# Second routing moved into the tail of the second attention

### What does this kernel compute?

```python
x = x + jnp.tanh(g_xattn[1]) * _L1_xattn_ref(_layernorm(x), ctx_768, ...)   # 8 batches x 512 tokens, D = 512
x = x + jnp.tanh(g_ffn[1]) * _L1_ffn_ref(_layernorm(x), gate_w, w1, w2, w3)

def _L1_ffn_ref(hidden_states, gate_w, w1, w2, w3):
    x = hidden_states.reshape(-1, D)
    scores = jax.nn.softmax(x @ gate_w.T, axis=-1)
    top_scores, sel = jax.lax.top_k(scores, K)               # K = 2 of E = 8
    sel_flat, scores_flat = sel.T.reshape(-1), top_scores.T.reshape(-1)
    order = jnp.argsort(sel_flat, stable=True)
    tok_sorted = order % N
    counts = jnp.bincount(sel_flat, length=E)
    y = _grouped_swiglu(x[tok_sorted], counts, w1, w2, w3)
    out = jnp.zeros((N, D), x.dtype).at[tok_sorted].add(y * scores_flat[order][:, None])
    return out.reshape(hidden_states.shape)
```

### What was edited?

`route_top2` and `route` are gone. Their work stands inside the second attention's block, in two parts: the columns of the first seven batches (56 assignments) in the last body but one, those of the eighth batch (8 assignments) behind the last body. Positions are counted per expert, a slot has a key of expert and chunk, `slots` lists the key of each slot, and `tokens` compares eight assignments' keys with the list in one instruction. GpSimd makes the 64 token one-hots; the products of the inversion are single-pass (fp32r). In the second experts, the pick of the weights (`weigh`) leaves `norm`, and a tile's gather waits for the pick of the tile before.

```diff
     def fetch(self, pool, t):
+        if self.gated and not t.first:
+            pool.wait_ge(self.picked, t.j)
+            pool.nop(nofuse=True)
...
     def norm(self, dve, t):
...
-        if self.gated:
-            for m in range(t.rm):
-                dve.wait_ge(self.p_in[m], before[m] * 16 + 16)
-            dve.tensor_tensor(self.pick[:, :, :], self.prow[:, :, :], ...).then_inc(self.picked, 1)
...
+    def weigh(self, dve, t):
+        for m in range(t.rm):
+            dve.wait_ge(self.p_in[m], t.j * 16 + 16)
+        dve.tensor_tensor(self.pick[:, :, :], self.prow[:, :, :], ...).then_inc(self.picked, 1)
...
                 for p in range(split, lead):
                     x.split_low(dve, FIRST, p)
+                if not done_x:
+                    x.weigh(dve, FIRST)
...
+SOON, LAST = QT * (B - 1), QT
+NS = 2 * SOON
+HOTS = 8
 def attention1(nc, k, ins):
...
             def _(pool):
...
+                def place(a0, a1):
+                    pool.wait_ge(made, N_MADE)
+                    pool.nop(nofuse=True)
+                    pool.wait_ge(row_made, 1 if a0 == 0 else 2)
+                    for a in range(a0, a1):
+                        pool.tensor_scalar(tokhot[:, a, :], k.iota_p[:, :], row[:, a:a + 1], tk[:, a:a + 1],
+                                           ALU.is_equal, ALU.mult).then_inc(tok_made, 1)
...
+                    if n == B:
+                        tables()
                     for s in range(STEPS1):
+                        if (n, s) == (B, 7):
+                            place(0, NS)
                         if s in NORM3_AT and 0 <= n - 1 < B:
                             root3(n - 1, NORM3_AT[s])
...
+                place(NS, NA1)
             @block.tensor
...
+                        if (n, s) == (B, 4):
+                            pe.wait_ge(hot_made, 1)
+                            nc.tensor.matmul(pm.rearrange("p (e a) -> p e a", e=E), tri1[:, :], oh[:, :, 0:NS], start=True, stop=True)
+                            nc.tensor.matmul(tot.rearrange("p (e a) -> p e a", e=E), ones[:, :], oh[:, :, 0:NS], start=True, stop=True)\
+                                .then_inc(counted, 1)
+                pe.wait_ge(hot_made, 2)
...
+                for g in range(NA1 // HOTS):
+                    pe.wait_ge(tok_made, HOTS * (g + 1))
+                    pe.wait_ge(slot_made, g + 1)
+                    for q in range(HOTS):
+                        a = HOTS * g + q
+                        mm = nc.tensor.matmul(inv, tokhot[:, a, :], H[:, g % 3, q, :], start=(a == 0), stop=(a == NA1 - 1))
+                    mm.then_inc(slot_used, 1)
             @block.vector
...
+                def top_two(a, z, o):
...
+                def places(a, z):
+                    n, second = z - a, a > 0
...
+                    dve.wait_ge(counted, 1 + second)
+                    then(dve.tensor_tensor_scan(inc_, con_, tot_, 0.0, ALU.mult, ALU.add))
+                    then(dve.tensor_tensor(flat, inc_, pm_, ALU.add))
...
+                    then(dve.tensor_copy(row[:, a:z], w_i[:, a:z]))
+                    dve.sem_inc(row_made, 1)
...
+                def slots():
...
+                def tokens():
+                    for g in range(NA1 // HOTS):
+                        if g >= 3:
+                            dve.wait_ge(slot_used, g - 2)
+                        dve.tensor_tensor(H[:, g % 3, :, :], ids.unsqueeze(1).to_broadcast([P, HOTS, CH1 + 1]),
+                                          key[:, HOTS * g:HOTS * g + HOTS].unsqueeze(2).to_broadcast([P, HOTS, CH1 + 1]), ALU.is_equal)\
+                            .then_inc(slot_made, 1)
...
+                        if (n, s) == (B, 1):
+                            top_two(0, SOON, 0)
+                        if (n, s) == (B, 4):
+                            places(0, NS)
+                top_two(SOON, NT, NS)
+                places(NS, NA1)
+                slots()
+                tokens()
...
         attention1(nc, k, ins)
-        route_top2(nc, k)
```

More of the change, by code:

```diff
@@ L946, in attention0 @@
     return sems, r_stored
[L949 to L1047, removed]
@@ L1050, in route_top2 @@
[L1050 to L1088, removed]
-                    hot = oh[:, :, c * NT:c * NT + NT].rearrange("p e t -> p t e")
-                    rk = rank[:, :].unsqueeze(1).to_broadcast([P, NT, E])
-                    then(dve.tensor_reduce(t, pr[:, :, :], AX.X, ALU.max))
-                    then(dve.tensor_tensor(cand[:, :, :], pr[:, :, :], wide(t), ALU.is_equal))
-                    then(dve.tensor_tensor(cand[:, :, :], cand[:, :, :], rk, ALU.mult))
-                    then(dve.tensor_reduce(c1[:, :], cand[:, :, :], AX.X, ALU.max))
-                    then(dve.tensor_tensor(cand[:, :, :], rk, wide(c1[:, :]), ALU.is_equal))
-                    then(dve.tensor_copy(hot, cand[:, :, :]))
-                    if c == 0:
-                        then(dve.scalar_tensor_tensor(pr[:, :, :], cand[:, :, :], -2.0, pr[:, :, :], ALU.mult, ALU.add))
-            @block.sync
-            def _(sp):
-                sp.wait_ge(shared, 1)
-                sp.dma_start(k.share[0:NTOK, :].rearrange("(t p) e -> p t e", p=P), part[:, :, :]).then_inc(stored, 16)
-                sp.wait_ge(stored, 16)
-        route(nc, k, "r1_", oh[:, :, :], k.idx1[:, :], k.te1[:, :], k.te1_hot[:, :, :])
@@ L1314, in norm @@
             dve.bn_stats(self.bst[:, m, :], self.X[:, m, :]).then_inc(self.stepped.sem, t.rby)
-        if self.gated:
-            for m in range(t.rm):
-                dve.wait_ge(self.p_in[m], before[m] * 16 + 16)
-            dve.tensor_tensor(self.pick[:, :, :], self.prow[:, :, :], self.k.te1_hot[:, ds(t.j, 1), :].to_broadcast([P, MT, E]), ALU.mult)\
-                .then_inc(self.picked, 1)
-            dve.wait_ge(self.picked, t.j + 1)
-            dve.tensor_reduce(self.wnext[:, :], self.pick[:, :, :], AX.X, ALU.add).then_inc(self.wnext_ready, 1)
         for m in range(t.rm):
@@ L1325, in norm @@
             dve.bn_aggr(self.mv[:, m, :], self.bst[:, m, :]).then_inc(self.stat.sem, t.rby)
+    def weigh(self, dve, t):
+        for m in range(t.rm):
+            dve.wait_ge(self.p_in[m], t.j * 16 + 16)
+        dve.tensor_tensor(self.pick[:, :, :], self.prow[:, :, :], self.k.te1_hot[:, ds(t.j, 1), :].to_broadcast([P, self.MT, E]), ALU.mult)\
+            .then_inc(self.picked, 1)
+        dve.wait_ge(self.picked, t.j + 1)
+        dve.tensor_reduce(self.wnext[:, :], self.pick[:, :, :], AX.X, ALU.add).then_inc(self.wnext_ready, 1)
     def scale(self, dve, t):
@@ L1643, in body @@
                         x.norm(dve, nxt)
+                        if gated:
+                            x.weigh(dve, nxt)
                         for pc in range(UP):
@@ L1695 @@
 NORM1_AT = {3: (2, 0), 4: (2, 1), 1: (1, 2), 2: (1, 3)}
+SOON, LAST = QT * (B - 1), QT
+NS = 2 * SOON
+HOTS = 8
+KEY = 64
+NTHR = KP1 + GROUPS
 def attention1(nc, k, ins):
@@ L1705, in attention1 @@
         bv, bo, bf = sb("bv", [P, DC]), sb("bo", [P, D]), sb("bf", [P, D])
-        kT, V = sb("kT", [P, DC, B * CL]), sb("V", [CL, B, D])
+        with nc.sbuf_tensor("a1_kT", [P, DC, B * CL], F32) as kT:
+            pass
+        late, V = sb("late", [P, DC * B * CL]), sb("V", [CL, B, D])
         kcur = sb("kcur", [P, 2, DC, 2, CL])
-        X, Y, G = sb("X", [P, 4, QT, D]), sb("Y", [P, QT, D]), sb("G", [P, 2, 2, D])
+        X = sb("X", [P, 4, QT, D])
+        with ExitStack() as old:
+            Y, G, xT, qT = (old.enter_context(nc.sbuf_tensor("a1_" + n, s, F32))
+                            for n, s in (("Y", [P, QT, D]), ("G", [P, 2, 2, D]), ("xT", [P, DC, S]), ("qT", [P, DC, S])))
+        tokhot = sb("tokhot", [P, NA1, P], F32R)
         bst, mv = sb("bst", [P, QT, 6]), sb("mv", [P, QT, 2])
@@ L1712, in attention1 @@
         veps3, rstd3 = sb("veps3", [P, QT]), sb("rstd3", [P, QT])
-        xT, qT = sb("xT", [P, DC, S]), sb("qT", [P, DC, S])
         Pr = sb("Pr", [P, 3, 2, 4, CL])
@@ L1718, in attention1, with scratch @@
         gated = sb("gated", [P, 2, D])
+        at = [0]
+        def scratch(*shape):
+            size, a = 1, at[0]
+            for n in shape:
+                size *= n
+            at[0] = a + size
+            assert at[0] <= DC * B * CL
+            v = late[:, a:a + size]
+            return v.rearrange("p (a b) -> p a b", a=shape[0]) if len(shape) == 2 else v
+        NT = B * QT
+        pr, part, cand = scratch(NT, E), scratch(NT, E), scratch(NT, E)
+        m, r, rank, ce = scratch(NT), scratch(NT), scratch(E), scratch(NA1)
+        cont, inc, off = scratch(NS * E), scratch(NS * E), scratch(E, NS)
+        contl, incl, offl = scratch(2 * LAST * E), scratch(2 * LAST * E), scratch(E, 2 * LAST)
+        local, row, cf, key, tk = (scratch(NA1) for _ in range(5))
+        count, pairs, odd, pinc, oinc, oexc = (scratch(E) for _ in range(6))
+        thr, t0, te, pex, ident_ = (scratch(NTHR) for _ in range(5))
```

(172 more changed lines are left out.)

### What does the profiler show before the change?

The page is one execution under the profiler, slowest core; times in us unless marked ns, Lnnn a source line. Parts: engine busy times, 40 slices in busy tenths (PEclk is TensorE's granted clock), DMA queues, the critical chain, the costliest instruction groups (busy, mean ns, idle before and its releaser), DMA issues. The chain is left out here.

```text
span 3936.0 us, 62730 instructions
## 1 busy us (share of the span) xinstructions
PE 3699.2 (94%) x21884; PEld 2922.1 (74%) x21884; DVE 2927.3 (74%) x4523; ACT 1904.5 (48%) x2703; POOL 1107.3 (28%) x1053
## 2 busy tenths in 40 slices
PE   7899999999899999999979999959999999999998
PEld 4556666566478888899965555549999999999997
DVE  5567766676668788787637888677888788888885
ACT  2555655556445555554425444414444444444443
POOL 2212211222001111111026565333333434333332
PEclk9999999999899999999989999959999999999999
DMA  4000010000247787776640221126877777776874
GB/s 161 29 32 16 27 35 30 32 13 18 81 170 271 245 288 248 265 268 208 203 153 33 70 94 51 54 87 209 237 234 236 229 216 238 237 238 208 237 233 128
DMA packets 386958, 596.53 MB, mean 152 GB/s; under 512 B 26559, under 2 KB 192511, under 8 KB 386559
## 3 DMA queue, kind: packets, MB, share of 16 engines
q1 hardware_dynamic: 352575, 521.68, 39.8%
q0 software_dynamic: 24864, 58.54, 6.9%
q10 hardware_dynamic: 9368, 14.33, 1.0%
HBM read 535.36 MB, written 59.12 MB: 151 GB/s over the span
## 5 line engine op out<-in xcount | busy, mean ns | idle before, releaser
L1308 DVE TENSOR_TENSOR e_all<-e_all_raw,e_WH 128x2048 fp32r<-128x2048 f32 x240 | 545.5, 2289 | 36.4 <-ACT e_WH L1302 36.3
L1467 PE MATMUL bank<-e_xh,e_WH 128*128 128x256 f32 x1984 | 563.5, 284 | 9.6 <-DVE e_xl L1339 5.4
L1467 PE MATMUL bank<-e_xh,e_all 128*128 128x256 f32 x1984 | 562.4, 283 | 0.0
L1467 PE MATMUL bank<-e_xl,e_WH 128*128 128x256 f32 x1984 | 562.3, 283 | 0.0
L1302 ACT ACTIVATE e_WH<-e_all_raw 128x2048 fp32r<-128x2048 f32 x240 | 458.3, 1911 | 186.5 <-DMA e_all_raw<-in_w 186.2
L1520 PE MATMUL bank<-e_WH,e_hh 128*128 128x512 f32 x1192 | 473.6, 397 | 0.0
L1520 PE MATMUL bank<-e_WH,e_hl 128*128 128x512 f32 x1192 | 468.4, 393 | 0.0
L1467 PEld LDWEIGHTS bank<-e_xh,e_WH 128*128 128x128 f32 x1984 | 379.2, 191 | 14.8 <-issue 13.0
L1467 PEld LDWEIGHTS bank<-e_xl,e_WH 128*128 128x128 f32 x1984 | 379.3, 191 | 0.9
L1467 PEld LDWEIGHTS bank<-e_xh,e_all 128*128 128x128 f32 x1984 | 379.2, 191 | 0.0
L1543 ACT ACTIVATE e_sil<-bank 128x256 f32<-128x256 f32 x248 | 95.2, 384 | 365.8 <-PE bank L1467 364.4
(11 more groups left out here) (378 smaller groups left out, 9417.5 us busy)
## 6 DMA issues: line engine op xcount, KB each, us to landing
e_all_raw<-in_w SPq DMA_DIRECT2D x320, 512.0 KB, 4.6
f_wl_raw<-in_w SPq DMA_DIRECT2D x120, 1024.0 KB, 5.6
e_all_raw<-in_w SPq DMA_DIRECT2D x80, 1024.0 KB, 5.4
e_rest_raw<-in_w SPq DMA_DIRECT2D x72, 1024.0 KB, 5.5
f_X<-in_x SPq DMA_DIRECT2D x32, 256.0 KB, 2.7
f_R<-in_x SPq DMA_DIRECT2D x32, 256.0 KB, 4.3
x<-f_R SPq DMA_DIRECT2D x32, 256.0 KB, 2.0
a_X<-x SPq DMA_DIRECT2D x32, 256.0 KB, 4.0
```

Source lines behind the costliest of these rows:

```text
L1308: dve.tensor_tensor(self.WL(p), self.raw(p), self.WH(p).bitcast(F32), ALU.subtract).then_inc(self.w_ready.sem, 1)
L1467: mm = nc.tensor.matmul(up[n % RING][:, q * ROWS:q * ROWS + ROWS], w, xx[:, c, :], start=(c == 0 and i == 0), stop=(c == DC - 1 and i == 2))
```

### What were the times without the change?

| what | value |
|---|---|
| median of 3 runs | 3938.39 us (3936.76 to 3938.75) |
| span of the profiled execution | 3936.0 us |
| busy PE / DVE / ACT / POOL | 3699.2 / 2927.3 / 1904.5 / 1107.3 us |
| share of the span | 94% / 74% / 48% / 28% |
| PE busy, 2540 to 2560 us | 17.17 of 20 us, granted clock 0.96 |
| PE busy, 2560 to 2580 us | 4.09 of 20 us, granted clock 0.59 |
| PE busy, 2620 to 2640 us | 4.12 of 20 us, granted clock 0.50 |
| PE busy, 2660 to 2680 us | 20.00 of 20 us, granted clock 1.00 |

### Faster or slower?

New time over old: 1.0043, so close to no change.

The changed kernel takes 3953.57 us (median of 5 runs, 3951.61 to 3957.8) against 3938.39 for the kernel before, 15.2 us slower: ratio of the runs 1.0043, 95% interval 1.003 to 1.0055 (the two medians alone give 1.0039). The profiled execution took 3954.33 us.

The account below looks back on a forecast made before the run. The prediction took a serial chain, not an engine at its peak, to bound the kernel where the change acts. With 35 us back and 40 paid, about 5 slower, it forecast 3943 us, range 3924 to 3960.

Parts of the forecast that it names:

- the inversion: One-hot inversion giving the token list, end of routing: eight 576-column one-hots cost 6 us, with TensorE and last steps 9.
- The sign and the balance: Whole kernel: 35 us back against 40 paid, about 5 slower; chances slower 0.37, within 0.2% 0.44, faster 0.19.
- a shorter chain behind the last logits: Routing between last logits and second experts' first gather: shrinks from 63 to about 28 us, 35 less.
- logits that come 39 us later: Tail: 56 GpSimd one-hots ahead of the last tile's rstd put the last logits near 2599, 39 us later.
- 1 us more for a gather: Second experts: the first tile's weight pick holds back the second tile's gather, perhaps 1 us.
- The one-hot's price: GpSimd in the tail: 0.7 us per 128-column one-hot, interpolated; 36 to 40 us for 56.
- The new chain: Routing left after the last logits, up to the first gather: about 28 us with the hand-over, instead of 63.
- the hand-over to the gather: Between token list and first gather of the second experts: counted within the chain's about 28 us, without its own size.
- Top-two, counts and places for the last batch: Right after the last logits: one batch's top-two and places, about 8 us.
- the list of slots: Before the inversion: 39 slot steps, 9 to 10 us, at 0.17 us and a semaphore per 8-column step.
- the 3 us allowed for TensorE and the last steps: In the inversion: TensorE and the last steps bring the eight one-hots' 6 us to 9.
- VectorE's eight comparisons: In the inversion: eight 576-column one-hots at about 0.75 us each, 6 us together.
- The way to the other side: Tail: if a GpSimd one-hot needs only 0.3 us, the block costs 17 us and the kernel ends near 3921.

### Why was the prediction right?

**Main cause.** The kernel became 15.2 us slower (3938.39 to 3953.57) because GpSimd makes 56 token one-hots of 128x128 in front of the last tile's rstd in its queue. They ran from 2555.75 to 2599.61 us, 43.9 us, and the rstd, whose input was there at 2558.08, began at 2599.49. The last norm, the last logits and the rest of the routing wait for it. With nothing changed but those 56 moved behind the rstd the kernel took 3928.81 us, 7.9 faster than the kernel before in the same comparison (3936.74); with 28 of them moved, 3933.01; with VectorE making them in 14.44 us at the same step, 3925.84.

**The sign and the balance held, and both sides of the sum were put too favourably.** The prediction set a shorter chain behind the last logits (35 us back) against logits that come 39 us later because of the one-hots, with 1 us more for a gather, and forecast 3943 us, 5 slower. It gave the largest chance, 0.44, to a change within 0.2%, and 0.37 to the slower kernel that came. From the first rstd of the tail to the copy of the first gather's indices it is 17.4 us more: the last logits came 44.4 us later, and the chain behind them was 27.0 us shorter (63.1 to 36.1). Both errors made the kernel slower than forecast, so neither hid the other: the time is 10.6 us above the forecast, within the stated 3924 to 3960.

**The one-hot's price was a little low.** Interpolated from GpSimd's 31- and 512-column instructions it was 0.7 us, in all 36 to 40 for the 56; it measured 43.86 / 56 = 0.78. The Trainium skill, page "GPSIMD Engine Reference", section "Engine selection", puts elementwise work on VectorE, calls GpSimd about twice as slow for operations with two inputs and says "1-input is roughly line-rate". The one-hot has one tensor input and two scalars per row, and it took 3.0 times as long on GpSimd as on VectorE (14.44 / 56 = 0.26 us). The choice of engine agrees with the runs; that one input would make the two engines about equal, as that remark may be read, does not.

**The new chain was the term that was mis-sized most.** Put at 28 us with the hand-over to the gather, it took 36.1. Top-two, counts and places for the last batch took 8.1 (2605.54 to 2613.59), as predicted; the list of slots 11.1 instead of 9 to 10, its 39 steps priced as 8 columns wide, where four are 320 wide and took 2.8 us; the inversion, which finds the token of each slot, 15.4 (2624.71 to 2640.07) instead of 9; the hand-over 1.6. The step of the inversion that failed is the 3 us allowed for TensorE and the last steps beside VectorE's 6. VectorE's eight comparisons cost 0.76 us each, as estimated at 0.75, but from the fourth on each waits for TensorE, 4.5 us in five waits:

```profile
2625.61 13.84 PE L1925 MATMUL bank<-a_H,a_tokhot 128*128 128x72 f32 x64 [14.93 <-DVE a_H L2187]
```

This row of TensorE's timeline of the changed kernel says 64 products in 13.84 us, 0.22 each, at the granted clock of 0.50, that is 1.2 GHz: TensorE set the pace of the inversion, and not VectorE. The chain's 8 us (35 back forecast, 27.0 found), 6 of them in the inversion, and the 5.4 by which the logits came later than forecast, less the 1 us for the gather, are the 12 us between the predicted 5 and the traced 17.4.

**What was not priced, and mattered little.** The places of the seven batches stand in VectorE's queue ahead of the third tile's norm. With the 56 one-hots moved behind the last rstd, that rstd came 14.7 us behind the tail's first (2539.49 to 2554.20), in the kernel before 12.4 (2542.64 to 2555.03): the places cost 2.3 us. The one-hots for their part delayed the rstd by 41.4 us and not by their whole 43.9, because GpSimd would have waited 2.4 us for the last variance anyhow, as it did with them moved behind. From the rstd to the logits it was 0.7 us more than before. Together that is the 44.4. The second tile's later gather, put at 1 us, did not show: from the copy of the first gather's indices to the end the kernel took 1311.0 us, before 1312.6.

**The way to the other side** that the prediction named was a one-hot of 0.3 us, with which the kernel would end near 3921 us. On GpSimd it was not so; on VectorE it was 0.26, and the kernel then took 3925.84, faster than before.

**Still open.** With the 56 moved behind the rstd, GpSimd's 64 one-hots (53.11 us) held the products up by 14.1 us. An arrangement that has neither wait was not run; from those 14.1 us, an estimate is at most another 14 off 3928.81.

### What carries over to other kernels?

When work is moved into another stage's "idle" engine, look at what stands behind it in that engine's queue: a 1 us rstd behind 44 us of one-hots delayed everything. Put filler behind the last instruction that the path needs, and price it per instruction times count on the engine that will run it. Then check the next limit as well: filler that nobody waits for at once is waited for later, if it is longer than the chain beside it.

### What did the runs show of the hardware?

TensorE's granted clock was 0.50 (1.2 GHz) through the whole inversion. The records show it busy for 13.84 of 15 us there in the changed kernel, and in the kernel before for 29.31 of 31:

```profile
2592.00:2623.00 31.00, 29.31 (x128) 28.15 (x128) 29.45 (x132) 0.00 (x0) 16.47 (x45) 0.50 0.00 1
```

This is a window of the kernel before, with the columns of the windows above. Ahead of it TensorE had been little busy (3.75 us of 21, from 2571 to 2592). A product was busy for 0.23 us there and 0.22 in the changed kernel, so the single-pass products are fewer, 64 records instead of 128, and not faster. VectorE was busy for 29.45 of the same 31 us, and its part of the inversion was cut as well (7.10 of 15 us), so it is not shown that halving the products alone shortened the inversion.

In the changed kernel GpSimd's one-hots took 0.78 us each, the 56 (43.86 us) while VectorE mostly stood still as well as the last eight (6.27) beside VectorE's steps of the list of slots. With the 56 moved behind the rstd they took 0.83 on average (53.11 / 64). There four of them took 4.81 us, 1.2 each, where VectorE ran three 576-column comparisons beside them:

```profile
2579.89 4.81 POOL L1787 TENSOR_SCALAR a_tokhot<-iota_p,a_late 128x128 fp32r<-128x128 f32 x4
2580.41 2.09 DVE L2187 TENSOR_TENSOR a_H<-a_late 128x576 fp32r<-128x576 f32 x3
```

The longest of these one-hots took 2.32 us. So in these runs GpSimd's price for an instruction was not the same beside every instruction of VectorE; why is not shown.
